# Half 0's norm and MLP moved one unit forward, half 1's second norm moved into unit 8, and half 0 first in the prologue

**Trace summary.** How to read it: one execution, slowest core, us unless ns; L and a number is a source line. 1 busy time by engine, 2 the same in 40 slices (tenths; PEclk the granted TensorE clock), 3 DMA queues, 4 the chain that set the end, 5 groups by cost and what they waited for, 6 DMA issues and landing times.

```text
span 273.5 us, 8239 instructions; the slowest of 8 cores (270.2 to 273.5 us)
## 1 busy us (share of the span) xinstructions
PE 227.4 (83%) x3314; PEld 141.2 (52%) x3314; DVE 177.8 (65%) x298; ACT 176.2 (64%) x420; POOL 113.9 (42%) x140
## 2 busy tenths in 40 slices
PE   1876799999998846769999999884589999999981
PEld 1454656676664413326776676551158565555430
DVE  2045669999996225756897987604199968788222
ACT  1366537888776667827787777565550777777870
POOL 3211827999988123344797969210000001111111
PEclk9985569999999985659999999998599999999998
DMA  6824000000004200000000330000216610000000
GB/s 155 254 63 99 0 0 4 4 4 2 2 4 102 56 2 0 2 0 2 4 2 0 81 79 4 2 2 2 65 29 156 156 40 11 23 19 22 20 10 19
DMA packets 7477, 10.28 MB, mean 38 GB/s; under 512 B 1904, under 2 KB 4112, under 8 KB 7440
## 3 DMA queue, kind: packets, MB, share of 16 engines
q1 hardware_dynamic: 6992, 8.98, 13.6%
q10 hardware_dynamic: 448, 0.79, 1.1%
HBM read 2.80 MB, written 0.52 MB: 12 GB/s over the span
## 4 chain that ended last, share of the span: by engine, by line
PE 71%; DVE 12%; ACT 9%; issue 5%; DMA 2%; DVEq 0%; ACTq 0%
PE ps L1039 12%; PE ps L1093 6%; PE ps L518 6%; PE ps L523 6%; PE ps L508 5%; PE ps L529 5%; DVE mneg L728 5%; PE ps L541 4%; PE ps L337 3%; DVE qx L712 3%; PE ps L322 3%; PE ps L547 2%; PE ps L404 2%; PE ps L388 2%; PE ps L313 2%
## 5 line engine op out<-in xcount | busy, mean ns | idle before, releaser
L806 POOL TENSOR_TENSOR kbx<-k,cst 64x1024 fp32r<-64x1024 f32 x30 | 63.0, 2101 | 32.8 <-ACT k L628 16.8
L728 DVE TENSOR_REDUCE mneg<-ps 128x8 f32<-128x512 f32 x64 | 42.6, 688 | 17.7 <-PE ps L508 16.6
L642 ACT ACTIVATE ex<-ps 128x512 f32<-128x512 f32 x64 | 34.8, 602 | 21.7 <-PE ps L529 20.3
L1145 DVE TENSOR_REDUCE m<-ps 128x1 f32<-128x512 f32 x64 | 39.9, 676 | 10.6 <-PE ps L1039 10.4
L1039 PE MATMUL ps<-rop,lop 127*128 127x512 f32 (+1 forms) x128 | 41.4, 438 | 1.6 <-ACT ex L1220 0.9
L712 DVE TENSOR_TENSOR qx<-q,cst 128x1024 f32<-128x1024 f32 x16 | 38.6, 2411 | 0.1
L1220 ACT ACTIVATE ex<-ps 128x512 f32<-128x512 f32 x64 | 34.7, 603 | 5.6 <-PE ps L1039 5.5
L1234 POOL TENSOR_TENSOR tmp<-nd,rcp 128x128 f32<-128x128 f32 x7 | 3.2, 460 | 76.0 <-DVE rcp L1161 76.0
L508 PE MATMUL ps<-kbx,qm 128*128 128x512 f32 x64 | 26.5, 462 | 4.4 <-DVE mneg L728 4.4
L1039 PEld LDWEIGHTS ps<-rop,lop 127*128 127x128 f32 (+1 forms) x128 | 22.3, 192 | 14.7 <-DVE m L1145 4.8
L523 PE MATMUL ps<-bst,keyhot 128*128 128x512 f32 x64 | 27.8, 435 | 0.0
(11 more groups left out here) (123 smaller groups left out, 353.9 us busy)
## 6 DMA issues: line engine op xcount, KB each, us to landing
kbx<-byr SPq DMA_DIRECT2D x4, 256.0 KB, 5.1
kbx<-bmq SPq DMA_DIRECT2D x4, 256.0 KB, 3.8
kbx<-bmq SPq DMA_DIRECT2D x8, 128.0 KB, 3.2
lop<-hi SPq DMA_DIRECT2D x6, 128.0 KB, 2.3
rop<-hi SPq DMA_DIRECT2D x6, 128.0 KB, 2.4
cst<-shape_constants SPq DMA_DIRECT2D x1, 752.0 KB, 10.4
xa<-x_dram ACTq DMA_DIRECT2D x2, 256.0 KB, 5.7
byk<-biases_dram SPq DMA_DIRECT2D x4, 128.0 KB, 9.5
```

The source lines that it names most:

```text
L642: nc.scalar.activation(ex[:, b, i, :], ps[:, EXP_BANKS[i], :], ACT.Exp).then_inc(a_exp, 1)
L728: nc.vector.tensor_reduce(mneg[:, b, NH * t:NH * t + NH], ps[:, 2 + at % 2, :].rearrange("p (h m) -> p h m", h=NH), AX_X, ALU.max, negate= ...
L806: nc.gpsimd.tensor_tensor(pairs(kbx, b, a)[r], k32[r, b].unsqueeze(2).broadcast_to([64, 2, NH, WTOK]), head8[r].unsqueeze(1).unsqueeze(3). ...
L1145: nc.vector.tensor_reduce(m16[:, i % 2, nb, half:half + 1], ps[:, m % 3, :], AX_X, ALU.max).then_inc(n_red, 1)
```

**Timings so far.**

| what | value |
|---|---|
| median of 3 runs | 275.31 us (274.9 to 275.43) |
| profiled execution, its own time | 275.27 us |
| span of its slowest core (core 1) | 273.5 us (cores: 270.2 to 273.5) |
| TensorE busy, share of the span | 227.4 us, 83% |
| VectorE busy | 177.8 us, 65% |
| ScalarE busy | 176.2 us, 64% |
| GpSimd busy | 113.9 us, 42% |
| chain that ended last | PE 71%, DVE 12%, ACT 9%, issue 5%, DMA 2% |

**Computes.**

```python
t = layernorm(x, pe_g, pe_b)                       # per token, over 32 channels
for i, shift in enumerate((0, 4)):                 # two Swin blocks
    h = layernorm(t, n1g, n1b); h = roll(h, -shift)
    # windows of 8 x 8 tokens, 8 heads of 4 channels
    q, k, v = h @ qw + qb
    o = softmax(q k' * scale + bias (+ mask)) v
    t = t + roll(o @ pw + pb, shift)
    t = t + gelu(layernorm(t, n2g, n2b) @ f1w + f1b) @ f2w + f2b
# then a non-local block over the 1024 tokens of each image
y = softmax(x' x) (Wg x + bg);  out = Wz y + bz + x
```

**Change tried.**

- The norm of half 0 in units 6 and 14 (before in banks 4 to 7, between the exponents and the sums) is done in banks 2 and 3, in two steps placed between the exponent-score matmuls. The first MLP product (`expand`) closes unit 6's turn, the GELU follows on ScalarE ahead of unit 7's exponents, and the second product (`contract`) stands ahead of unit 7's sums. In the last three units `project` comes before the next unit's maxima, and the residual of the last but two units one turn earlier.
- Half 1's second norm in the second block (`norm 3`) is done in banks 2 and 3 inside unit 8's exponent scores, after half 1's MLP residual. Unit 10's projections move behind unit 8's sums.
- After unit 7 the order is: norm 3 of half 0 (`centred`, `variances`) around unit 7's denominators, then the projections of units 6 and 7.
- In the prologue half 0's two norms come first and unit 0's projections directly behind them; half 1's second norm moves into the first unit's maxima. `keep_clock` at the start goes from 6 matmuls to 2 and the 6 ahead of the first maxima go. VectorE makes unit 0's (and 8's) `qx` and keys from PSUM.
- `split` of half 0 moves ahead of the last unit's `ots`.

```diff
+        def two_banks(at):
+            return ps[:, 2:4, at:at + 2 * P].rearrange("p b (c t) -> p c b t", c=2)
+        def centred_pairs(pe, n, h, src):
+            for c in range(2):
+                for j in range(QUAD):
+                    at = quarter(n, h, j)
+                    for i in (2 * c, 2 * c + 1):
+                        r = slice(C * i, C * i + C)
+                        mm = nc.tensor.matmul(ps[C * j:C * j + C, 2 + i % 2, P * c:P * c + P], centre[r, r], src[r, at:at + P],
+                                              start=True, stop=True)
+                if c == 0:
+                    between_pairs(pe, mm)
+            mm.then_inc(s_cen[h], 1)
...
 def att_tensor
+            late_tokens = u0 + 2 if blk == 1 else None
...
+                within(0)
                 kind = masked_kind(u)
                 for i in range(IMGS):
...
+                    if i == 1:
+                        within(1)
...
+            def first_half_norm(part):
+                if part == 0:
+                    pe.wait_ge(a_res, u0 + n // 2)
+                    pe.wait_ge(a_mxx, end - 1)
+                    centred_pairs(pe, mlp, 0, src)
+                else:
+                    variances_pairs(pe, mlp, 0)
+            def second_half_norm(part):
+                if part == 0:
+                    pe.wait_ge(s_mres[1], 1)
+                    centred_pairs(pe, 3, 1, xb)
+                else:
+                    variances_pairs(pe, 3, 1)
+            values(u0, 0, u0)
             queries_keys(u0, 0)
-            values(u0, 0, u0 + 1)
             ahead(0)
...
-            queries_keys(u0 + 1, 1)
-            if blk == 0:
-                keep_clock(1, 6)
-                pe.wait_ge(s_bk0, 64)
...
+                if u == end - 2:
+                    exp_scores(u, b, first_half_norm)
+                elif waiting:
+                    exp_scores(u, b, second_half_norm)
+                else:
+                    exp_scores(u, b, lambda part: None)
+                if late:
+                    project(u - 2, b, u + 1)
                 if u == end - 1:
+                    denominators(u - 1, 1 - b)
+                    contract(pe, blk, 0)
+                    sums(u, b)
+                    break
+                if u == end - 2:
                     pe.wait_ge(s_ln[0], mlp + 1)
+                if waiting:
+                    pe.wait_ge(s_ln[1], 4)
+                max_scores(u + 1, 1 - b, 0)
...
-                if u == end - 2:
-                    pe.wait_ge(a_exp, 4 * u + 4)
-                    pe.wait_ge(a_res, u0 + n // 2)
-                    centred(pe, mlp, 0, src)
-                sums(u, b)
-                if u == end - 2:
-                    variances(pe, mlp, 0)
...
+                if u == end - 2:
                     pe.wait_ge(a_red, 4 * end)
                     expand(pe, blk, 0)
-            denominators(end - 1, 1)
-            project(end - 2, 0, end)
-            contract(pe, blk, 0)
             if blk == 0:
                 pe.wait_ge(s_mres[0], 1)
                 centred(pe, 3, 0, xb)
+            denominators(end - 1, 1)
+            if blk == 0:
                 variances(pe, 3, 0)
+            project(end - 2, 0, end)
             project(end - 1, 1, end)
+            if blk == 0:
+                keep_clock(3, 2)
 def att_scalar
+                if u == end - 2:
+                    squares_pairs(act, mlp, 0)
...
+                    if i == 2 and u == end - 2:
+                        logs_pairs(act, mlp, 0)
...
                 if u == end - 2:
-                    squares(act, mlp, 0)
+                    table(GELU)
                 sums_copy(u, b)
...
                 if u == end - 2:
-                    deviations(act, mlp, 0)
-            table(GELU)
-            for f in range(2):
-                gelu(act, blk, 0, f)
-            table(EXP_AND_LN)
+                    for f in range(2):
+                        gelu(act, blk, 0, f)
+                    table(EXP_AND_LN)
 def att_vector
-                if u == end - 1:
-                    normalised(dve, mlp, 0, tokens, hn)
-                if u - 3 >= u0:
+                if u0 <= u - 3 and u < end - 2:
                     residual(u - 3)
                 if u + 1 < end:
                     spread(u + 1, 1 - b)
+                if u >= end - 3:
+                    residual(u - 2)
+                if u + 1 < end:
                     for at in range(4):
+                        if u == end - 2 and at == 3:
+                            normalised(dve, mlp, 0, tokens, hn)
                         maxima(u + 1, 1 - b, at)
...
 TensorE's program, the prologue
-            keep_clock(1, 6)
+            keep_clock(1, 2)
             pe.wait_ge(s_x[0], 16)
             centred(pe, 0, 0, xa)
+            keep_clock(1, 1)
+            variances(pe, 0, 0)
             centred_aligned(pe, 0)
-            variances(pe, 0, 0)
             pe.wait_ge(s_x[1], 16)
             pe.wait_ge(s_ln[0], 1)
             centred(pe, 0, 1, xa)
+            level_tensor(pe)
+            pe.wait_ge(s_rest, 16)
+            for blk in range(2):
+                fold_tensor(blk)
+            pe.wait_ge(s_aff[0], 1)
+            pe.wait_ge(s_sq[1], 1)
+            centred(pe, 1, 0, xa)
+            keep_clock(2, 1)
+            variances(pe, 1, 0)
+            pe.wait_ge(s_ln[0], 2)
+            variances(pe, 0, 1)
+            pe.wait_ge(s_fold, 2)
             centred_aligned(pe, 1)
...
-            pe.wait_ge(s_fold, FOLDED)
-            pe.wait_ge(s_onehot, 1)
             def first_scores(step):
-                if step == 2:
+                if step == 0:
+                    pe.wait_ge(s_aff[1], 1)
+                    pe.wait_ge(s_ln[1], 1)
+                    centred(pe, 1, 1, xa)
+                    for blk in range(2):
+                        fold_values(pe, blk)
+                    pe.wait_ge(s_onehot, 1)
+                elif step == 1:
+                    variances(pe, 1, 1)
+                else:
                     pe.wait_ge(s_ind, 1)
...
             def second_half(step):
                 if step == 0:
+                    variances(pe, 2, 1)
+                    keep_clock(3, 3)
+                elif step == 1:
                     pe.wait_ge(s_ln[1], 3)
                     expand(pe, 0, 1)
-                elif step == 1:
+                else:
+                    pe.wait_ge(a_mxx, UNITS0 + 1)
                     contract(pe, 0, 1)
-                else:
-                    pe.wait_ge(s_mres[1], 1)
-                    centred(pe, 3, 1, xb)
-                    variances(pe, 3, 1)
-                    pe.wait_ge(s_ln[1], 4)
```

More of the change, by code:

```diff
@@ L324, in variances, with between_pairs, variances_pairs, squares_pairs @@
             mm.then_inc(s_var[h], 1)
+        def two_banks(at):
+            return ps[:, 2:4, at:at + 2 * P].rearrange("p b (c t) -> p c b t", c=2)
+        pair_steps = [0]
+        def between_pairs(pe, mm):
+            pair_steps[0] += 1
+            mm.then_inc(s_pair, 1)
+            pe.wait_ge(s_pair, pair_steps[0])
+        def centred_pairs(pe, n, h, src):
[9 more added lines that the diff above has]
+            mm.then_inc(s_cen[h], 1)
+        def variances_pairs(pe, n, h):
+            pe.wait_ge(s_sq[h], n + 1)
+            for c in range(2):
+                for i in range(QUAD):
+                    for j in (2 * c, 2 * c + 1):
+                        r = slice(C * j, C * j + C)
+                        mm = nc.tensor.matmul(ps[C * i:C * i + C, 2 + j % 2, 2 * P + P * c:2 * P + P * c + P], share[r],
+                                              sq[r, h, i * P:(i + 1) * P], start=True, stop=True)
+                if c == 0:
+                    between_pairs(pe, mm)
+            mm.then_inc(s_var[h], 1)
+        def squares_pairs(act, n, h):
+            act.wait_ge(s_cen[h], n + 1)
+            nc.scalar.activation(sq[:, h].rearrange("p (c b t) -> p c b t", c=2, b=2), two_banks(0), ACT.Square)\
+                .then_inc(s_sq[h], 1)
+        def logs_pairs(act, n, h):
+            act.wait_ge(s_var[h], n + 1)
+            nc.scalar.activation(lnv[:, h].rearrange("p (c b t) -> p c b t", c=2, b=2), two_banks(2 * P), ACT.Ln,
+                                 bias=const("eps")).then_inc(s_ln[h], 1)
         def aligned(h):
@@ L376, in hidden, with folded @@
             return ps[:, (2, 4)[h] + f, :]
-        def folded(h):
-            return ps[:, (2, 6)[h]:(4, 8)[h], 0:HALF // 2]
+        def folded(blk, h):
+            first = 2 if h == 0 or blk == 0 else 6
+            return ps[:, first:first + 2, 0:HALF // 2]
         def expand(pe, blk, h):
@@ L509, in max_scores, with exp_scores @@
                                  kbx[:, b, t].rearrange("p h m -> p (h m)"), start=True, stop=True).then_inc(a_mx, 1)
-            def exp_scores(u, b):
+            def exp_scores(u, b, within):
                 pe.wait_ge(a_k32, u + 1)
@@ L559, in project @@
                 mm.then_inc(a_pr, 1)
```

(142 more changed lines are left out.)

100 lines of the change are left out of this document (47 added, 53 removed).

**Forecast.** No engine is full where the change acts; three serial chains at about half the granted clock bound it. Gains of 5.5, 8 and 4.5 us minus 5 gave 13 us faster, 262.3 us; range 256.5 to 269 in 8 of 10 cases.

**Outcome.** New time over old: 0.9872, so faster.

| | before | changed |
|---|---|---|
| median time, 4 runs each | 275.17 us | 271.45 us (270.51 to 272.87) |
| ratio | | 0.9872, 95% interval 0.9829 to 0.9915 |
| span of the slowest core, profiled execution | 273.5 us | 270.3 us |
| median span of the 8 cores, profiled execution | 272.2 us | 267.1 us |
| TensorE's mean granted clock, lowest and highest core | 0.90 to 0.91 | 0.91 to 0.96 |

The kernel is 3.7 us faster; 13 were forecast, and the range (256.5 to 269) missed the time. The median core gained about 5 us. The slowest one gained less, because the cores now differ more: in the four runs the slowest is 1.9 to 4.1 us behind the median core, in fourteen runs of the kernel before it was 0.8 to 2.6.

A forecast was written before the change was run, and what follows sets the result against it.

The forecast's parts named there:

- Prologue, forecast 5.5 us: Start to unit 0: fewer clock-keeping matmuls, earlier projections for unit 0 and no second keep_clock take off 5.5 us.
- the 1.5 us for fewer clock-keeping matmuls at the start: Start of the prologue: 4 of 6 keep_clock calls go, tokens land a little after the constants, saving about 1.5 us.
- Between the blocks, forecast 8 us: GELU table load to unit 8's exponent scores: about 5 us off up to its projections, about 3 us after.
- GELU with its two table loads: Between the blocks: table loads, GELU and contract hidden behind unit 7 take about 5 us off before unit 8's projections.
- Half 1's norm inside unit 8's scores: From unit 8's projections to its exponent scores: norm no longer wholly ahead of the scores, MLP still is; about 3 us.
- Behind unit 15, forecast 4.5 us: After unit 15: the norm that starts at 190.75 us comes about 4.5 us earlier by the same move.
- Late turns, forecast 5 us of cost for six units: Last three turns of each block: project and residual before maxima, GELU and norm steps cost 0.8 us a unit, 5 in all.

**Why the prediction was wrong.**

The main cause: the change takes 11.9 us out of three serial stretches (the prologue, the seam between the blocks, the stretch behind unit 15), and the attention turns give 8.0 of them back; what is left, 4 to 5 us on the median core, is 3.7 on the slowest. The forecast had 18 us of gains and 5 of costs. All four things that it named happened; the gains were sized too high by 6.1 us, the costs too low by 3.0. Times of stretches and turns are medians over the 8 cores, from the copy of one unit's sums to the next unit's; for the long stretches traces of kernels that are alike there differ by about 1 us.

- **Prologue, forecast 5.5 us.** The sum counted how much earlier the first unit's projections and maxima could start. They did: the projections came 3.6 us earlier (21.41 against 24.96), the first maxima 6.6. But the end of the stretch is the first unit's sums, and they came 2.1 us earlier; with the old prologue put back alone the median core was 2.0 us slower. This step failed: a lead at the head of a chain was taken for a lead at its end. One term of it missed by itself: the 1.5 us for fewer clock-keeping matmuls at the start hardly show in the copy of unit 0's windows, at 19.84 us against 19.98. The traces show two things between head and end; neither was tried alone. The second unit's projections, whose maxima stand ahead of the first unit's sums, got no lead at all (29.55 against 28.88 us): they wait for ScalarE, which first finishes half 1's norm, moved there. And the exponent scores, started earlier, fall further into the spell at the lower granted clock (1.2 GHz, 0.50 from 31 to 36 us in both kernels): they take 5.4 us (31.22 to 36.65 us, core 4) where before they took 4.6 (35.66 to 40.21, core 1).
- **Between the blocks, forecast 8 us.** From unit 7's sums to unit 8's the median is 35.16 us before and 28.20 after, 7.0 less. The next turn gives 1.7 back, as unit 10's projections stand behind unit 8's sums. Net 5.3. GELU with its two table loads now runs before unit 7's exponents, as forecast; that share was not run alone, but with half 1's norm and unit 10's projections back at their old places the way from unit 7 to unit 9 still took 38.81 us instead of 43.18, so 4.4 us of the 5 forecast for it are there. Half 1's norm inside unit 8's scores, for which 3 us had been counted, is the term that was sized wrong: against those 38.81 us the changed kernel took 37.91, and other kernels with the norm inside the scores 36.7 at the least, so it is worth 0.9 to 2.1. And through GpSimd it costs 1.8 us in turn 13, so that the kernel without it was not slower but faster, 269.91 us against 271.45.
- **Behind unit 15, forecast 4.5 us.** Measured 2.8, and 3.6 when the second block's end was put back. Six traces with the new end took 37.3 to 38.3 us here and the two with the old one 41.1 and 41.9, so anything from 2.8 to 4.6 is possible: right in kind, and too high by up to 1.7 us.
- **Late turns, forecast 5 us of cost for six units.** Measured 6.3 (2.4 in the first block, 3.9 in the second). The forecast spread it evenly at 0.8 us a unit. This step failed in kind as well, since it had no term for GpSimd. Turns 6 and 14 grow by 3.1 us each with the norm's steps, the projection and the table load (1.3 of it the statistics, by the kernel that leaves them out; the rest was not divided), and turns 7 and 15, which lost work, shrink by 1.6. Turn 13 grows by 2.3 us because TensorE, with a projection now ahead of the next maxima, waits 1.7 us for GpSimd's `ots`. With the projections and residuals of turns 5, 6, 13 and 14 at their old place that wait went, turn 13 took 7.99 us again and the kernel 268.31 us, 3.1 less than the changed one. With GpSimd relieved instead, by norm 3 at its old place or by the memsets out of the turns, turn 13 took 8.55: of its 2.3 us the order alone is 0.6, and 1.8 is GpSimd's lateness, which costs nothing in the old order. For the second block gains and costs of the move cancel: with its end as before the kernel took 271.14 us, the same within the intervals.
- **The clock.** The forecast made no difference between the cores. The granted clock of the same 20 us between the blocks, in one execution of the changed kernel, on cores 4 and 2 (the columns are start and end us, length, busy times of PE, PEld, DVE, ACT and POOL with counts, granted clock, DMA share, GB/s):

```profile
104.00:124.00 20.00, 17.79 (x215) 8.55 (x212) 9.70 (x18) 10.57 (x22) 4.57 (x6) 0.57 0.01 2
```

```profile
104.00:124.00 20.00, 15.62 (x239) 7.72 (x239) 13.26 (x21) 13.16 (x33) 6.10 (x7) 0.91 0.01 2
```

Core 4 spends nearly all of it at the lower level of 1.2 GHz and needs 30.7 us from unit 7 to 8, core 2 needs 27.1. In the kernel before all cores needed 35.1 to 35.9, at 0.59 to 0.66 over the same 20 us. The metric is the slowest core, so a shorter stretch that escapes the low clock on some cores only gives the median more than the metric. In this execution core 4 is 2.5 us over the median in that stretch, and ends 3.2 us behind the median core, where before the slowest was 1.3 behind: most of what makes the median's 5 us 3.7.

The wait for GpSimd has a history, which the page of the profile before already hinted at with GpSimd's `kbx` as its costliest group. In the changed kernel's turn 13 GpSimd's pair of `kbx` operations takes 4.76 us beside a `qx` of 1.58 on VectorE, and GpSimd idles only 0.23 us ahead of it; with norm 3 put back, or the memsets taken out of the turns, the same pair takes 3.88 us beside a `qx` of 2.13, and turn 13 falls to 8.55 us in both. In the kernel before, the pair took 4.29 us beside a `qx` of 2.55. So the two engines hold each other up, and the change shifted the loss towards GpSimd. The two operations of the pair show how: in the changed kernel they take 1.90 and 2.78 us. `qx` is issued at 154.99 us, during the first, and the second lasts 0.88 longer than the first. With norm 3 put back `qx` comes at 154.82 us, 2.8 us after the pair's start, so during the second, and then it is `qx` that is stretched. The Trainium skill, "SBUF — State Buffer", section "Who interferes with whom", says that a VectorE instruction with two SBUF inputs contends with a GpSimd instruction that reads SBUF, and that issue order decides who blocks; `qx` and `kbx` are such instructions, and the trace agrees: 1.58 with 4.76 us in one order, 2.13 with 3.88 in the other.

For the table loads, the Trainium skill, "ScalarE: Activation LUTs", section "What ACT_TABLE_LOAD costs", has 1283 ns for the load itself; the trace agrees with 1.28 us. The section counts about 2.66 us with a drain for a whole switch; here a switch took no more than the load: in the kernel before (core 1) ScalarE's copy ends at 94.47 us, the load starts at 94.49, and the first GELU at 95.79.

**What to carry to other kernels.**

Work that is pulled out of a serial stretch into a pipelined loop is paid for in the loop: add up each engine's turn, the helper engines' too, before the gain is counted, and measure turn by turn at a fixed milestone. An instruction moved forward on an in-order engine must have its operand by then, under the load of the engine that makes it; here a projection moved ahead of the maxima cost 2.3 us in turn 13, where GpSimd had no slack, and 0.9 in turn 5, where it had some. And a lead at the head of a chain counts only as far as it survives to the chain's last link.

**What the runs showed of the hardware.**

- GpSimd and VectorE hold each other up when both read SBUF: in the turns of the second block the pair of `kbx` operations took 3.88 to 4.90 us and `qx` 1.22 to 2.93 us. A `qx` issued during the first of the pair stretched the second from 1.90 to 2.78 us; one issued during the second was stretched itself, to 2.13.
- How far GpSimd had fallen behind decided which: the pair of turn 13 took 4.76 us where unit 10's windows were late and every turn had a memset, and 3.88 where either was taken away.
- TensorE's low-clock spell between the blocks had about the same length on all cores before (mean granted clock 0.59 to 0.66 over 20 us), and in the changed kernel differed among cores of one execution (0.57 to 0.91 over the same 20 us), with 1.9 to 4.1 us between the median and the slowest core from run to run.
- A switch of ScalarE's table took its load of 1.28 us and nothing besides, between back-to-back instructions.
